# A six-stage transformer kernel: products of ones in TensorE's waits, constants in shorter pieces, router steps further apart, four scatters under way

### What is the reference?

```python
x = x + 0.5 * L0_ffn(_ln(x));  x = x + L0_attn(_ln(x));  x = x + 0.5 * L0_ffn(_ln(x))
x = x + 0.5 * L1_ffn(_ln(x));  x = x + L1_attn(_ln(x));  x = x + 0.5 * L1_ffn(_ln(x))

# L0_ffn: layer norm with gain and bias -> h; 7 routed experts, top 2, capacity 732, and one shared expert
idx, gates = top_k(h @ Wr, 2); pos = cumsum(onehot(idx)) - 1
xe[idx, pos] = h[tok]                         # a scatter to a buffer of expert rows
ye = silu(xe @ W1) * (xe @ W3) @ W2           # each expert
out = scatter_add(gates * ye) + silu(h @ W1s) * (h @ W3s) @ W2s

# L0_attn: Nystrom attention, 16 heads, 64 landmarks, 6 rounds of an iterative inverse
# L1_ffn: 16 experts that choose tokens
affinity = exp(sinkhorn(2 * x @ gate_query.T, 6 rounds)); gates, idx = top_k(affinity, 64)
y = gelu(x[idx] @ w1 + b1) @ w2 + b2; out = scatter_add(gates * y)

# L1_attn: quaternion q/k/v/o projections: each is a 256x256 matrix put together from four
# 64x64 blocks with signs, and a bias that is a signed sum of four 64-vectors; 16 heads, softmax
```

### Which lines change?

```diff
@@ Ffn0.order
-        seq += [("norm", n, i, i + 4) for i in (0, 4)] + [("wrr", n), ("wt", n, 0)]
-        seq += [("tp", n, h, c) for h in range(2) for c in range(2)]
+        seq += [("norm", n, i, i + 4) for i in (0, 4)] + [("wrr", n), ("wt", n, 0), ("fill", n, 8 if self.first else 2)]
+        seq += [("tp", n, h, c) for h in range(2) for c in range(2)] + [("fill", n, 0 if self.first else 3)]
...
-            slots[k + k // 4].append(it)
+            slots[k + k // 2].append(it)
...
-            s0 = 7 + 4 * (h - 2)
+            s0 = 7 + 5 * (h - 2)
...
-                slots[s0 + k].append(it)
+                slots[s0 + k + k // 2].append(it)
             if h % 2:
-                slots[s0 + 4].append(("best", n, h // 2))
-        slots[32].append(("oh", n))
-        slots[33].append(("tot", n))
-        slots[34].append(("pos", n))
+                slots[s0 + 5].append(("best", n, h // 2))
+        slots[38].append(("oh", n))
+        slots[39].append(("tot", n))
+        slots[40].append(("pos", n))
         for k in range(8):
-            slots[35 + k].append(("scat", n, k))
-        slots[44] += [("xr", n, 0), ("xr", n, 1), ("xput", n, 7)]
+            slots[41 + k].append(("scat", n, k))
+        slots[50] += [("xr", n, 0), ("xr", n, 1), ("xput", n, 7)]
@@ Ffn0.pool, scat (four semaphores scat0 to scat3 in place of one)
             for m in range(8 * it[2], 8 * it[2] + 8):
+                left = 16 * (2 - (m % 8) // 4)
+                if self.call or m >= 4:
+                    w.wait_ge(*p.at(f"scat{m % 4}", it, left))
                 e.indirect_dma_start(
...
@@ Ffn1.order
+        four = len(self.front.bs) == 4
+        seq.append(("fill", n, 5 if four else 1))
+        for st in self.front.rounds():
+            seq += st
+            if 0 < st[0][3] < 5 and st[0][4]:
+                seq.append(("fill", n, 3 if four else 1))
+        seq += [("mh", n, 0), ("mh", n, 1), ("mk", n, 0), ("at", n), ("topk", n), ("idx", n), ("b2", n), ("fill", n, 4)]
@@ Ffn1.pe
+        elif k == "topk":
+            for left in range(6, -1, -1):
+                c.fill(e, w, 7, 2)
+                w.wait_ge(*p.at("tk", it, left))
@@ Ffn1, Consts1: where the pieces stand, and what they are
-    CONSTS1 = 7, 11, 15, 19, 23, 27, 31, 35, 39, 42, 43, 45, 46, 49, 51, 54
+    CONSTS1 = 7, 11, 15, 19, 23, 27, 31, 35, 37, 39, 41, 43, 45, 47, 49, 51, 53, 55, 57, 60
-        self.items = [("c1", k) for k in ("small", "sign", *"qkvo", *self.SUMS, "bi", "high", "split", "j", "bv", "rows1",
-                                          "rows")]
+        self.items = [("c1", k) for k in ("small", "sign", "q0", "q1", "k0", "k1", "v0", "v1", "o0", "high", "o1", "split",
+                                          "b00", "bi", "b01", "j", "b10", "bv", "b11", "rows1", "rows")]
@@ Consts1.pool: a weight piece is 2 products instead of 4; a bias sum is made of 3 and 4 wide operations
-            for ci in range(4):
+            for ci in (0, 2) if it[1][1] == "0" else (1, 3):
...
-            for co in (2 * half, 2 * half + 1):
-                d = self.BVO[:, x, 64 * co:64 * co + 64]
+            d, part = self.BVO[:, x, :].rearrange("p (a o) -> p a o", o=64), self.BT[x]
...
+                    e.tensor_tensor(two, two, part[:, q, :].unsqueeze(1).broadcast_to([128, 2, 64]), op).then_inc(*p.one("cp"))
```

More of the change, by code:

```diff
@@ L163, in mm3 @@
         return e.matmul(o, lh, rl, start=False, stop=stop, skip_group_check=True)
+    def fill(self, e, w, bank, times):
+        w.wait_ge(*self.p.at("ones", ("start",)))
+        for _ in range(times):
+            e.matmul(self.bank(bank), self.ONES[:, :], self.ONES[:, :].unsqueeze(1).broadcast_to([128, 4, 128]), start=True,
+                     stop=True, skip_group_check=True)
     def loaded(self, w, q):
@@ L235 @@
         "best": {"best": 1}, "oh": {"oh": 1}, "tot": {"ax": 1, "ad": 1}, "pos": {"ax": 1, "ad": 1, "gd": 1, "ge": 1, "rows": 1},
[1 row of a table removed]
+        "xt": {"ax": 1, "aa": 1, "fh": 1, "al": 1}, "scat": {f"scat{k}": 32 for k in range(4)},
         "consts": {"k0": 1, "wr": 1, "gb": 48}, "wrr": {"wr": 1}, "zero": {"xz": 16},
@@ L393, in pe @@
         k = it[0]
-        if k == "up":
+        if k == "fill":
+            c.fill(e, w, 3, it[2])
+        elif k == "up":
             s, h = it[2:]
@@ L547, in act @@
             w.wait_ge(*p.at("gi", ("gi", n, e_)))
-            w.wait_ge(*(p.at("sca", ("sca", n, e_ - 2)) if e_ >= 2 else p.at("scat", ("scat", n, 7))))
+            if e_ >= 2:
+                w.wait_ge(*p.at("sca", ("sca", n, e_ - 2)))
+            else:
+                self.scattered(w)
             for t in range(4):
@@ L728, in positions, with scattered @@
         e.tensor_copy(c.ROWS.bitcast(U32), self.RF).then_inc(*p.one("rows"))
+    def scattered(self, w):
+        for k in range(4):
+            w.wait_ge(*self.c.p.at(f"scat{k}", ("scat", self.call, 7)))
     def pool(self, e, w, it):
@@ L759, in pool @@
                     in_=self.Z[:, m % NT, :], in_offset=None, bounds_check=E0 * CAP0 - 1,
-                    oob_is_err=False).then_inc(*p.dma("scat"))
+                    oob_is_err=False).then_inc(*p.dma(f"scat{m % 4}"))
         elif k == "xr":
             e_ = it[2]
-            w.wait_ge(*p.at("scat", ("scat", n, 7)))
+            self.scattered(w)
             if e_ >= 2:
@@ L857 @@
     ORDER = """
-        stats00 stats01 root00 stats02 nrm00 stats03 root01 ht001 ht000 nrm01 cv0 stats10 ht011 ht010 qk000 stats20
+        stats00 stats01 root00 stats02 nrm00 stats03 root01 ht001 ht000 nrm01 cv0 stats10 ht011 ht010 fill0 qk000 stats20
         stats13 lm000 stats11 qk010 na010 qk001 lm010 na000 qk011 lm001 la010 lm011 vv03 na001 vv00 stats12
@@ L971, in pe @@
         mm = lambda o, l, r, a=True, z=True: e.matmul(o, l, r, start=a, stop=z, skip_group_check=True)
+        if k == "fill":
+            return c.fill(e, w, 0, 6)
         if not self.COUNTS.get(k, {}).get("pp"):
@@ L1258, in dve @@
             return
-        if k in ("consts", "wa"):
+        if k in ("consts", "wa", "fill"):
             return
@@ L1912 @@
     rooms = ()
-    CONSTS1 = 7, 11, 15, 19, 23, 27, 31, 35, 39, 42, 43, 45, 46, 49, 51, 54
+    CONSTS1 = 7, 11, 15, 19, 23, 27, 31, 35, 37, 39, 41, 43, 45, 47, 49, 51, 53, 55, 57, 60
     COUNTS = {"b1": {"gb": 16}, "b1t": {"b1t": 1, "b1c": 1}, "io": {"io": 2, "b2z": 1}, "mh": {"wh": 1}, "mk": {"wo": 1}, "b2": {"b2l": 32, "b2": 1},
-              "xput": {"xo": 16}, "at": {"atp": 1, "ata": 1}, "topk": {"topk": 1},
+              "xput": {"xo": 16}, "at": {"atp": 1, "ata": 1}, "topk": {"topk": 1, "tk": 7},
               "idx": {"ixd": 1, "ixp": 1, "ixv": 1}, "in": {"ax": 1, "aa": 1, "al": 1},
@@ L1976, in order @@
             seq.append(self.before.items[0])
-        seq += [it for st in self.front.rounds() for it in st]
-        seq += [("mh", n, 0), ("mh", n, 1), ("mk", n, 0), ("at", n), ("topk", n), ("idx", n), ("b2", n)]
+        four = len(self.front.bs) == 4
[5 more added lines that the diff above has]
+        seq += [("mh", n, 0), ("mh", n, 1), ("mk", n, 0), ("at", n), ("topk", n), ("idx", n), ("b2", n), ("fill", n, 4)]
         seq += [("gr", n, e_, bb) for e_ in range(2) for bb in range(2)]
@@ L2052, in pe @@
             self.free(w, it)
-        if k == "b1t":
+        if k == "fill":
+            c.fill(e, w, 7, it[2])
+        elif k == "topk":
+            for left in range(6, -1, -1):
+                c.fill(e, w, 7, 2)
+                w.wait_ge(*p.at("tk", it, left))
+        elif k == "b1t":
             w.wait_ge(*p.at("gb", ("b1", n)))
@@ L2202, in dve @@
                     w.wait_ge(*p.mine())
-                    e.match_replace(dst, g8, src, -1.0).then_inc(*p.one("dv"))
+                    e.match_replace(dst, g8, src, -1.0).then_inc(*p.one("tk"))
         elif k == "idx":
@@ L2262, in pool @@
         if k == "c1":
-            if it in self.before.items[1:10]:
+            if it[1] in self.before.PIECES:
                 e_ = self.CONSTS1[self.before.items.index(it) - 1] // 4
@@ L2350 @@
     BS = ((1, -1, -1, -1), (1, 1, 1, -1), (1, -1, 1, 1), (1, 1, -1, 1))
-    SUMS = "bvo0", "bvo1", "bvo2", "bvo3"
-    MADE = {"bi": ("cv", "bi"), "qk": ("cp", "k"), "vo": ("cp", "o"), "bvo": ("cp", "bvo3"), "rows": ("cr", "rows"),
+    PIECES = "sign", "q0", "q1", "k0", "k1", "v0", "v1", "o0", "o1", "b00", "b01", "b10", "b11"
+    MADE = {"bi": ("cv", "bi"), "qkv": ("cp", "v1"), "vo": ("cp", "o1"), "bvo": ("cp", "b11"), "rows": ("cr", "rows"),
             "sign": ("cp", "sign"), "split": ("cs", "split"), "bv": ("cv", "bv")}
@@ L2375, in __init__ @@
         self.BH = pt("BH", [128, 8], F32R)
-        self.items = [("c1", k) for k in ("small", "sign", *"qkvo", *self.SUMS, "bi", "high", "split", "j", "bv", "rows1",
-                                          "rows")]
+        self.items = [("c1", k) for k in ("small", "sign", "q0", "q1", "k0", "k1", "v0", "v1", "o0", "high", "o1", "split",
```

(36 more changed lines are left out.)

### Where does the old version spend its time?

One profiled execution on the slowest core, in us unless ns is written; L12 is line 12 of the kernel. 1 busy time (PEld: TensorE's weight loads), 2 busy tenths in 40 slices (PEclk: granted clock), 3 DMA queues, 4 the chain that ended last, 5 costly groups with the idle time before them and its releaser, 6 DMA issues.

```text
span 3007.4 us, 52929 instructions
## 1 busy us (share of the span) xinstructions
PE 2731.4 (91%) x21463; PEld 2153.7 (72%) x21463; DVE 1809.1 (60%) x3698; ACT 1650.5 (55%) x2482; POOL 614.1 (20%) x556
## 2 busy tenths in 40 slices
PE   7999999997999979999999946986999999994898
PEld 5788999995767667889999936884433444332898
DVE  7655555558877776555555577775635463436776
ACT  4434545543443444345555425774787878891676
POOL 0063112131000000631121354652000000001343
PEclk9999999998999989999999968997999999996999
DMA  5134334231000021343342345763442342513675
GB/s 183 57 128 114 91 84 99 74 89 55 3 2 2 2 54 57 126 116 91 84 99 74 86 135 155 198 177 84 95 127 52 96 83 60 120 36 114 174 202 144
DMA packets 241729, 287.23 MB, mean 96 GB/s; under 512 B 31114, under 2 KB 218726, under 8 KB 241486
## 3 DMA queue, kind: packets, MB, share of 16 engines
q1 hardware_dynamic: 205054, 226.01, 26.1%
q0 software_dynamic: 34848, 56.28, 9.2%
q10 hardware_dynamic: 1584, 1.57, 0.2%
HBM read 204.75 MB, written 87.93 MB: 97 GB/s over the span
## 4 chain that ended last, share of the span: by engine, by line
PE 70%; DVE 15%; issue 5%; ACT 5%; DMA 3%; POOL 3%; DVEq 0%; POOLq 0%; SPq 0%; ACTq 0%
PE PS L161 15%; PE PS L2851 15%; PE PS L162 15%; PE PS L163 14%; PE PS L971 6%; DMA GR<-xn_scratch,SM 1%; DVE SM L178 1%; POOL xa_scratch L2301 1%; ACT FW L507 1%; ACT Z L550 1%; DVE FW L585 1%; PE PS L468 1%; PE PS L458 1%; DVE PROD L577 1%; PE PS L2941 1%
## 5 line engine op out<-in xcount | busy, mean ns | idle before, releaser
L2998 ACT ACTIVATE P<-PS 128x1024 f32<-128x1024 f32 x512 | 487.6, 1041 | 105.7 <-PE PS L2851 103.5
L161 PE MATMUL PS<-FH,FW 128*128 128x366 f32 (+1 forms) x1408 | 508.9, 361 | 11.2 <-DVE FH L611 5.6
L162 PE MATMUL PS<-FH,FW 128*128 128x366 f32 (+1 forms) x1408 | 500.9, 356 | 0.0
L163 PE MATMUL PS<-FH,FW 128*128 128x366 f32 (+1 forms) x1408 | 498.5, 354 | 0.0
L501 ACT ACTIVATE FHH<-PROD 128x366 fp32r<-128x366 f32 (+1 forms) x352 | 195.3, 555 | 496.5 <-DVE PROD L577 496.5
L580 DVE TENSOR_TENSOR FHH<-PROD,FHH 128x366 fp32r<-128x366 f32 (+1 forms) x352 | 210.1, 597 | 218.7 <-ACT FHH L501 218.7
L161 PE MATMUL PS<-FW,FHH 128*122 128x256 f32 (+1 forms) x1184 | 338.2, 286 | 1.5 <-DVE FHH L580 1.5
L162 PE MATMUL PS<-FW,FHH 128*122 128x256 f32 (+1 forms) x1184 | 333.7, 282 | 0.0
L163 PE MATMUL PS<-FW,FHH 128*122 128x256 f32 (+1 forms) x1184 | 333.0, 281 | 0.0
L577 DVE TENSOR_TENSOR PROD<-SIL,PS 128x366 f32<-128x366 f32 (+1 forms) x352 | 207.1, 588 | 186.8 <-PE PS L163 184.0
L161 PEld LDWEIGHTS PS<-FH,FW 128*128 128x128 f32 x1408 | 267.2, 190 | 36.8 <-ACT SIL L497 8.1
(11 more groups left out here) (453 smaller groups left out, 5452.5 us busy)
## 6 DMA issues: line engine op xcount, KB each, us to landing
WS<-L_ffn_w_dram SPq DMA_DIRECT2D x256, 256.0 KB, 3.6
WST<-L_ffn_W_dram SPq DMA_DIRECT2D x168, 256.0 KB, 3.6
S<-parts_scratch SPq DMA_DIRECT2D x60, 384.0 KB, 7.9
parts_scratch<-PT SPq DMA_DIRECT2D x28, 512.0 KB, 3.7
Z<-xe_scratch POOLq DMA_DIRECT2D x14, 777.8 KB, 8.0
WST<-L_ffn_W1s_dram SPq DMA_DIRECT2D x40, 256.0 KB, 2.8
WST<-L_ffn_W3s_dram SPq DMA_DIRECT2D x40, 256.0 KB, 3.4
WST<-L_ffn_W2s_dram SPq DMA_DIRECT2D x40, 256.0 KB, 4.1
```

The source lines that it names most:

```text
L161: e.matmul(o, lh, rh, start=start, stop=False, skip_group_check=True)
L162: e.matmul(o, ll, rh, start=False, stop=False, skip_group_check=True)
L163: return e.matmul(o, lh, rl, start=False, stop=stop, skip_group_check=True)
L2998: e.activation(self.PR[K % 3][:, 2 * jj:2 * jj + 2, :].rearrange("p a b -> p (a b)"), c.pair(2 * ((2 * K + jj) % 3)), ACT.Exp, scale=0.25) ...
```

### How fast was the old version?

| what | value |
|---|---|
| median of 3 runs | 3012.02 us (3006.71 to 3012.6) |
| the profiled execution: time, span | 3009.11 us, 3007.4 us |
| mean granted clock of TensorE | 0.958 |
| PE busy | 2731.4 us (91%) |
| DVE, ACT, POOL busy | 1809.1, 1650.5, 614.1 us |
| PE waits in the page's list of waits: top-k's end (L2066 <- DVE L2238) | 38.4 us in 2 |
| Sinkhorn (L1558 <- DVE L1646, L1553 <- DVE L1621) | 33.2 us in 11, 10.5 us in 2 |
| first transposes of Ffn0, Attn1, Attn0 (L451, L2861, L986 <- DVE L205) | 20.9, 17.1, 12.5 us |
| router (L468 <- DVE L611, L468 <- DVE L616, L451 <- DVE L616) | 11.5, 4.9, 4.5 us |
| gathers of Ffn1 (L2074 <- DMA) | 19.9 us in 11 |
| float32 product of ones, 128x512, in the router (L479) | 630 ns mean of 4 |

### Faster or slower?

Change in run time: +0.45%.

The changed kernel took 3021.51 us (median of 10 runs, 3019.39 to 3029.77) and the kernel before 3010.1 us in the same series; the ratio is 1.0045, 95% interval 1.0033 to 1.0056, about 13.5 us (the medians are 11.4 us apart). The profiled execution has a span of 3024.0 us (before 3007.4) and a mean granted clock of 0.970 (before 0.958): TensorE is busier (93%) and its clock higher, and the kernel is slower. The profiled execution took 3025.7 us, 4 us above the median, so its span shows 16.6 us.

A forecast was written before the change was run, and what follows sets the result against it. TensorE was taken to bound the kernel nearly everywhere (2731.4 us busy of 3007.4). Gains of 13 (clock), 10 (constants) and 6 (router waits) against 25 us of stalls summed to -4 us: 3008 us predicted, range 2982 to 3032.

The forecast's parts named there:

- The sum: Whole kernel: -13 for the clock, -10 for the constants, -6 for router waits, +25 for stalls, giving -4 us.
- The late slots with the spaced steps: Both Ffn0: pos two steps (about 17 us) later costs 25 us of stalls; shorter router waits give back about 6.
- The products of ones: Run inside TensorE's waits to keep its clock up: about 13 us back, after 2 to 4 us for overruns.
- The shorter constants: First Ffn1's loop: some 15 us shortfall against the last Ffn1; shorter pieces on GpSimd should return 10 us.
- holding back the scatters: Ffn0: four scatters under way does not lengthen them, since they already go one per 1.5 us.
- The wait for the rows: Rows land near 283, so TensorE stands still some 13 us in the first Ffn0, some 12 in the second.
- The slack: First Ffn0, kernel before: read-back landed near 266.5, TensorE reached the first xt at 269.6, 3 us to spare.
- The router's 6 us: Router's waits of 11.5, 4.9 and 4.5 us: about 6 us gained.
- The clock: After long waits TensorE runs at the lower level while it has work; avoiding this brings about 13 us.
- six starts: Starts after long waits at the lower clock; windows of 25 us showed 3 and 4 us lost.
- a way to a slower time: Stalls drop the clock again and four scatters are too few at times: each Ffn0 loses 20 us, ending near 3026 us.

The follow-up runs named there:

- the new slots alone: Kernel before with the change's router slots only (steps further apart, pos in slot 40, scatters from 41); scatters not held back, no products of ones, constants as before: 3034.22 us, ratio 1.0083.

### Why was the prediction wrong?

**What set the outcome.** The item that computes the scatter's rows was put six slots (two steps of TensorE work) later, and the step that reads the scattered rows stayed where it was. TensorE, which takes its items in order, then waited 16.4 us in the first Ffn0 and 15.0 us in the second for the first expert's rows, where it had not waited at all. With the old slots put back in the changed kernel, and nothing else, it took 2997.5 us in place of 3021.5, and the wait was gone. With the late slots alone in the kernel before, router steps as they were, it took 3038.4 us against 3010.5. The forecast of 3008 us (2982 to 3032) saw this wait, and held the measured time in its range, but called for a small gain, and 13.5 us were lost.

**The sum, term by term.** The sum was -4 us and the ratio says +13.5, 17.5 us apart. The late slots with the spaced steps stood in it at +19 (25 for the rows less 6 for the router) and cost 26 by the ratios, 24 by the medians. The products of ones stood at -13 and gave 4 by the ratios, 6 by the medians, not clear of nothing. The shorter constants stood at -10 and holding back the scatters at nothing: a kernel with these two alone took 3003.9 us against 3010.5, 8 us less by the ratio. So about 9 us of the miss are the products of ones, 7 the slots (which had no price for what follows a stall) and 2 the rest. That the measured time fell in the range is owed to the range's width.

**The wait for the rows: the mechanism right, and rightly sized.** The forecast had two waits of 13 and 12 us; 16.4 and 15.0 were measured. What counts is how much later TensorE goes on. Between the changed kernel with the old slots and with the late ones that is 10.1 us in the first Ffn0 (270.4 and 280.5) and, counted from the stage's own start, 9.7 in the second (257.9 and 267.6): 19.8 together, where the forecast's 25 less the router's 6 is 19. Two of its numbers were off and set each other off. Beside the kernel before, the scatters began 11.2 us later (173.8 for 162.6), not 17, because the router's steps ahead of them got quicker; with the late slots and the steps as before they began 16.7 later. The slack was not 3 us: the first of the two reads lands 6.2 us after its issue, where 8 had been taken, the median of both, so the rows were there at 264.4 and TensorE came at 269.6. Then 11.2, plus 4.3 for holding back (97.5 us from first scatter to last, for 93.2), less 5.2 of slack, gives 10.3, against the 10.9 measured.

**The router's 6 us: rightly added, and too small.** The forecast subtracted 6 us for shorter router waits from a sum that had a wait of TensorE behind them. A gain ahead of a wait is lost in it, unless what is waited for comes sooner too. Here it did: the router's steps lie ahead of the scatters as well. In the kernel before with the late slots alone TensorE went on 13.7 and 11.7 us later than before, with the steps spaced as well 6.9 and 7.4, and the waits were as long (13.6 and 13.2 us, 13.4 and 13.2). So 6.8 and 4.3 us of the spacing were kept, 11 together.

**The clock: this is the step that failed.** "With the products of ones run inside the waits I expect about 13 us back" was the largest gain in the sum. With the old slots, where TensorE waits for no rows, the kernel took 2997.5 us with them and 3003.9 without: 4 us by the ratios, 6 by the medians, with intervals that overlap (0.9941 to 0.9974, 0.9962 to 0.9982). With the late slots it took 3021.5 us with them and 3029.2 without, 6 us by the ratios, again with intervals that overlap. The sum had counted six starts at 3 to 4 us each from the mean clock of windows, as if every product at 1.2 GHz delayed the end, and had taken off only 2 to 4 us in all for fills that outlast their wait. The timeline of the changed kernel's Attn0 shows otherwise:

```profile
712.00 1.97 PE L1013 MATMUL PS<-IDENT,ZBUF 128*128 128x128 f32 x8 [6.11 <-DVE ZBUF L213]
713.76 7.33 PE L170 MATMUL PS<-ONES 128*128 128x512 f32 x12
720.53 0.80 PE L161 MATMUL PS<-HB,WAS 128*128 128x512 f32 x1
```

Before, the projection's products followed the transposes at once, at 702.04, and their first 24 took 7.5 us from first start to last. Now they start 6.8 us behind the first of six fills (12 instructions), which stand behind the stage's first transposes and not ahead of them, and take 5.7. That is 6.8 us paid for 1.8. Not all of it reaches the stage's end: over the whole of Attn0 the three kernels with fills took 369.8 to 372.4 us from its first transposes to the next stage's, and the five without 367.8 to 369.9, some 2 us in the mean. In the first Ffn0 eight fills ran at the start; the clock was down again when the first real products began (granted clock 1.00 from 6 to 12 us, 0.57 from 18 to 22), which came 0.43 us apart for 3 us, and with the old slots its first expert was reached at 270.4, where it had been 269.6 before and was 269.4 without fills. The second Ffn0 shows a gain, of 2 to 4 us: 257.9 us to its first expert with fills and the old slots, 259.9 and (before) 261.9 without; and with the late slots 267.6 with and 271.6 without, so the wait for the rows did not eat it. About 1 us more is gained on the way from there to the first Ffn1's gathers.

Put together, these gains and losses cancel: TensorE starts the first gather's transposes in the first Ffn1 at 1820.7 us with and without fills with the old slots, and at 1847.5 and 1847.3 with the late ones. Behind that point no fill stands in the first Ffn1's loop, and from the loop's end to the last gather the three kernels with fills took 949.1 to 953.2 us, the five without 949.2 to 954.3. So the landmarks find no net gain of the fills, the medians one of 4 to 6 us that is not clear of noise, and nothing finds 13.

**The stall's second price.** Behind each wait the clock is at its lower level: in the first Ffn0 the products come 0.43 us apart at first, with a granted clock of 0.57 from 265 to 281 us. The stretch from the first `xt` to Attn0 took 423.0 to 423.5 us in the five kernels that waited and 421.6 in the three that did not; the one from the second `xt` to the first Ffn1's gathers 503.3 to 504.1 against 501.0 to 502.2. The sum had none of these 3 to 4 us; the forecast named such a loss only as a way to a slower time. With the 19.8 us of the two restarts they are some 23 of the 24 to 26 us that the slots cost.

**The constants: near what was forecast.** Forecast were 10 us. No run had them alone. The loop of the first Ffn1, from the first gather's transposes to the last, took 207.3, 209.8 and 213.7 us in the three kernels with the long pieces and 200.2 to 203.6 in the five with short ones: means of 210.3 and 201.7, 8.6 us apart. On GpSimd a weight piece had stood 4.1 us ahead of an expert's scatters and gathers, and stands 1.5 to 2.2 us there now. The pair before and after alone shows 6.5.

**Holding back to four scatters** was taken to cost nothing: it made the stretch from first to last scatter 4.3 and 5.9 us longer than before. But with those waits taken out the rows were read back only 2.6 us sooner in the first Ffn0 and TensorE went on no sooner in the second (268.5 us from the stage's start, for 267.6), and the kernel took 3019.2 us (1.0027 against 1.0045, intervals that overlap). What it does to the time is not settled.

### What carries over to other kernels?

When a producer is moved later in a static order, take the slack to its first reader in the trace, from the landing of that very transfer and not from a median over several, and then either move the reader too or count the wait. A gain ahead of that wait may be added to the sum only as far as it also brings on what is waited for; here it did, as the quickened steps lay ahead of both. Filling TensorE's waits raised the mean clock (0.959 to 0.978 with the old slots) and gained 0 to 6 us of 3000: a higher mean clock is no measure of time gained. Count a fill as a loss where it still runs when the next real products are ready, as the six in Attn0 did. Long pieces of side work on the queue that issues gathers were worth cutting short, some 8 us here.

### What did the runs show of the hardware that was not expected?

- One float32 product of 128x512 is two instructions: six fills are the 12 in the row at 713.76. At the upper clock six instructions behind one another span 2.79 us with a last one of 0.59, some 0.44 us from start to start, against 0.23 us for float32r of the same shape (starts at 23.56 and 23.79 us in the changed kernel). A fill of ones is therefore some 0.9 us, not the 0.63 us of its row's mean.
- Sixteen such instructions back to back ended 11.9 us into the span, and with 1.6 us and 2.4 us of waits and 16 transposes behind them the clock was down again at 18.3 us (granted clock 1.00 from 6 to 12 us, 0.57 from 18 to 22):

```profile
1.74 10.15 PE L170 MATMUL PS<-ONES 128*128 128x512 f32 x16 [1.74 <-POOL ONES L3326]
13.53 1.06 PE L461 MATMUL PS<-IDENT,Z 128*128 128x128 f32 x8 [1.64 <-DVE Z L213]
14.85 1.09 PE L461 MATMUL PS<-IDENT,Z 128*128 128x128 f32 x8 [0.26 <-DVE Z L213]
18.31 0.77 PE L161 MATMUL PS<-FH,FW 128*128 128x512 f32 x1 [2.36 <-DVE FH L624]
18.87 0.63 PE L162 MATMUL PS<-FH,FW 128*128 128x512 f32 x1
```

- The same loop in two kernels with the same code for it, before and with the new slots alone, took 207.3 and 213.7 us. From that loop's last gather to the last Ffn1's, six kernels took 949.1 to 951.0 us and two (scatters not held back; old slots and no products of ones) 953.2 and 954.3, for no cause that these runs show. Differences of a few us from a single trace say little.
